# Grouped attention: keys and values kept in float32, low halves made by GpSimd

## What was changed

The keys (gc_kf) and values (gc_vf) of a unit are written by ScalarE in float32, and their high halves are views of the upper two bytes. The low halves of both are made by GpSimd from SBUF, where VectorE made them from PSUM, and TensorE's waits for a bank go by ScalarE's writes alone. The values have two buffers where they had four. VectorE folds the running maximum from 448 to 224 columns (single), TensorE transposes two blocks of it where it had four, and it spreads the result with transposes where it had matmuls. In TensorE's order the first group of values moves ahead of the transposes and the third group of squares ahead of the spreading. VectorE's variance and GpSimd's inverse come earlier too.

```diff
-VW = 258
-VIEWS = True
...
-        kh = env.sb(ctx, "gc_kh", [P, 2, NP], BF16)
+        kf = env.sb(ctx, "gc_kf", [P, 2, NP], F32)
         kl = env.sb(ctx, "gc_kl", [P, 2, NP], BF16)
-        vb = env.sb(ctx, "gc_vb", [P, GKV, NTT, VW], BF16)
+        vf = env.sb(ctx, "gc_vf", [P, 2, NTT, GD + 2], F32)
+        vl = env.sb(ctx, "gc_vl", [P, 2, NTT, GD], BF16)
...
+        m1 = env.z[:, 2, :][:, 0:QN]
+        kh = kf[:, :, :].bitcast(BF16).rearrange("p u (n w) -> p u n w", w=2)[:, :, :, 1]
+        vh = vf[:, :, :, :].bitcast(BF16).rearrange("p u t (d w) -> p u t d w", w=2)[:, :, :, :, 1]
...
@@ gpsimd
+            def key_low(p, g):
+                h = p[1] % 2
+                pool.wait_ge(k_hi, number(p) * NG + g + 1)
+                pool.tensor_tensor(kl[:, h, group(g)], kf[:, h, group(g)], kh[:, h, group(g)], ALU.subtract).then_inc(k_ready, 1)
+
+            def value_low(p, g):
+                h, at = p[1] % 2, slice(g * GT, (g + 1) * GT)
+                pool.wait_ge(v_hi, (number(p) + 1) * NG + g + 1)
+                pool.tensor_tensor(vl[:, h, at, :], vf[:, h, at, 0:GD], vh[:, h, at, 0:GD], ALU.subtract).then_inc(v_ready, 1)
 
             def step(w, s_, p):
                 if p:
                     for g in range(NG):
                         square_low(p, g)
+                        key_low(p, g)
+                    value_low(p, 0)
+                    inverse(p)
                 if s_:
                     low(s_, 0)
+                    low(s_, 1)
                 if p:
-                    inverse(p)
+                    value_low(p, 1)
                 if s_:
-                    low(s_, 1)
                     low(s_, 2)
+                if p:
+                    value_low(p, 2)
@@ tensor: keys, values, weigh, maxima, spread, step
-                    pe.wait_ge(v_ready, u * NG + g + 2)
+                    pe.wait_ge(v_hi, u * NG + g + 2)
                 else:
-                    pe.wait_ge(k_ready, u * NG + 1)
+                    pe.wait_ge(k_hi, u * NG + 1)
...
-                    pe.wait_ge(k_ready, u * NG + g + 2)
+                    pe.wait_ge(k_hi, u * NG + g + 2)
                 else:
-                    pe.wait_ge(v_ready, u * NG + 4)
+                    pe.wait_ge(v_hi, u * NG + 4)
...
-                    pe.wait_ge(v_ready, (u + 2) * NG)
+                    pe.wait_ge(v_ready, (u + 1) * NG)
...
-                        for i, (part, c, cols) in enumerate(((hi, 0, 129), (hi, 130, 128), (lo, 0, 129))):
-                            m = pe.matmul(ps[0:HQ, PV_BANK, f * 130:f * 130 + cols], part, vb[:, k, t, c:c + cols],
+                        values_hi, values_lo = vh[:, k % 2, t, 0:GD + 1], vl[:, k % 2, t, :]
+                        for i, (part, val) in enumerate(((hi, values_hi), (hi, values_lo), (lo, values_hi))):
+                            m = pe.matmul(ps[0:HQ, PV_BANK, f * 130:f * 130 + val.shape[-1]], part, val,
...
-                for j in range(4):
-                    m = pe.transpose(ps[0:HQ, MAX_BANK, j * P:(j + 1) * P], m2[:, j * HQ:(j + 1) * HQ], env.ident[:, :])
+                for j in range(2):
+                    m = pe.transpose(ps[0:HQ, MAX_BANK, j * P:(j + 1) * P], m1[:, j * HQ:(j + 1) * HQ], env.ident[:, :])
...
-                    m = pe.matmul(ps[:, MAX_BANK, f * HQ:(f + 1) * HQ], mt[:, f:f + 1].broadcast_to([HQ, P]),
-                                  env.ident[0:HQ, 0:HQ], start=True, stop=True)
+                    m = pe.transpose(ps[:, MAX_BANK, f * HQ:(f + 1) * HQ], mt[:, f:f + 1].broadcast_to([HQ, P]),
+                                     env.ident[0:HQ, 0:HQ])
...
                 if p:
                     keys(p, 2)
+                    values(p, 0)
                 if s_:
                     maxima(s_)
                 if p:
-                    values(p, 0)
...
                     squares(p, 0)
                     squares(p, 1)
+                    squares(p, 2)
...
                 if p:
-                    squares(p, 2)
                     values(p, 1)
@@ scalar
-                act.activation(kh[:, p[1] % 2, group(g)], src, ACT.Identity, bias=env.col("bk1", p[1])).then_inc(k_hi, 1)
+                act.activation(kf[:, p[1] % 2, group(g)], src, ACT.Identity, bias=env.col("bk1", p[1])).then_inc(k_hi, 1)
...
-                act.activation(vb[:, p[1], g * GT:(g + 1) * GT, 0:GD],
+                act.activation(vf[:, p[1] % 2, g * GT:(g + 1) * GT, 0:GD],
@@ vector
-            def keys(p, g):
-                v.wait_ge(k_hi, number(p) * NG + g + 1)
-                v.scalar_tensor_tensor(kl[:, p[1] % 2, group(g)], ps[:, BANK[g % 2], 0:wide(g)], env.col("bk1", p[1]),
-                                       kh[:, p[1] % 2, group(g)], ALU.add, ALU.subtract).then_inc(k_ready, 1)
-
-            def values(p, g):
-                v.wait_ge(v_hi, number(p) * NG + g + 1)
-                at = slice(g * GT, (g + 1) * GT)
-                v.tensor_tensor(vb[:, p[1], at, 130:VW], ps[:, BANK[(g + 1) % 2], :].rearrange("p (t d) -> p t d", t=GT),
-                                vb[:, p[1], at, 0:GD], ALU.subtract).then_inc(v_ready, 1)
...
-                    v.tensor_tensor(m2, pair, run, ALU.max).then_inc(mx_ready, 1)
+                    v.tensor_tensor(m2, pair, run, ALU.max).then_inc(m2_own, 1)
+
+            def single(unit):
+                u = number(unit)
+                v.wait_ge(m2_own, u + 1)
+                if not (isinstance(u, int) and u == 0):
+                    v.wait_ge(mt_ps, u)
+                v.tensor_tensor(m1, m2[:, 0:QN], m2[:, QN:2 * QN], ALU.max).then_inc(mx_ready, 1)
...
-                v.tensor_reduce(mt[:, :], ps[0:HQ, MAX_BANK, :].rearrange("p (h f t) -> p f h t", h=2, f=2),
-                                AX.XY, ALU.max).then_inc(mt_ready, 1)
+                v.tensor_reduce(mt[:, :], ps[0:HQ, MAX_BANK, 0:2 * P].rearrange("p (f t) -> p f t", f=2),
+                                AX.X, ALU.max).then_inc(mt_ready, 1)
```

More of the change, by code:

```diff
@@ L1688, in grouped_context @@
         one16 = env.sb(ctx, "gc_one16", [P, 1], BF16)
-        if not VIEWS:
-            ph = env.sb(ctx, "gc_ph", [P, 2, NTT, QN], BF16)
         sq = env.x_chan[:, :, :].rearrange("p k n -> p (k n)")[:, 0:NP]
         m2 = env.z[:, 0:2, :].rearrange("p t d -> p (t d)")[:, 0:2 * QN]
[L1694 to L1697, removed]
+        sqh = sq.bitcast(BF16).rearrange("p (n w) -> p n w", w=2)[:, :, 1]
+        m1 = env.z[:, 2, :][:, 0:QN]
         w32 = s[:, 0, :, :].rearrange("p t q -> p (t q)")[:, 0:2 * KD * GKV * GD].rearrange("p (n k e) -> p n k e", n=2, k=KD)
+        kh = kf[:, :, :].bitcast(BF16).rearrange("p u (n w) -> p u n w", w=2)[:, :, :, 1]
+        vh = vf[:, :, :, :].bitcast(BF16).rearrange("p u t (d w) -> p u t d w", w=2)[:, :, :, :, 1]
         def high_of(h, lo, hi, a, b):
-            if not VIEWS:
-                return ph[:, h, lo:hi, a:b]
             return s[:, h, lo:hi, :].bitcast(BF16).rearrange("p t (q w) -> p t q w", w=2)[:, :, a:b, 1]
@@ L1716, in grouped_context @@
         run_first, run_own = sem("run_first"), sem("run_own")
+        m2_own = sem("m2_own")
         mx_ready, mt_ps, mt_ready, mb_ps = sem("mx_ready"), sem("mt_ps"), sem("mt_ready"), sem("mb_ps")
-        d_ready, e_ready, p_hi, p_ready = sem("d_ready"), sem("e_ready"), sem("p_hi"), sem("p_ready")
+        d_ready, e_ready, p_ready = sem("d_ready"), sem("e_ready"), sem("p_ready")
         pv_ps, ro_ready, o_ready = sem("pv_ps"), sem("ro_ready"), sem("o_ready")
@@ L1775, in _ @@
             pool.memset(one16[:, :], 1.0)
-            pool.memset(kh[:, :, NS:], 0.0)
+            pool.memset(kf[:, :, NS:], 0.0)
             pool.memset(kl[:, :, NS:], 0.0)
             pool.memset(sq[:, NS:], 0.0)
-            if not VIEWS:
-                pool.memset(sqh[:, NS:], 0.0)
             pool.memset(sql[:, NS:], 0.0)
@@ L1785, in _ @@
             pool.wait_ge(m_loaded, 32)
-            for k in range(GKV):
-                m = pool.tensor_tensor(vb[:, k, :, 128:130], bcast(valid[:, :], 2, 2), bcast(valid[:, :], 2, 2), ALU.mult)
+            for h in range(2):
+                m = pool.tensor_tensor(vf[:, h, :, GD:GD + 2], bcast(valid[:, :], 2, 2), bcast(valid[:, :], 2, 2), ALU.mult)
             m.then_inc(ones_ready, 1)
@@ L1801, in low @@
                 lo, hi, h = n * CT, (n + 1) * CT, unit[1] % 2
-                pool.wait_ge(e_ready if VIEWS else p_hi, number(unit) * CH + n + 1)
+                pool.wait_ge(e_ready, number(unit) * CH + n + 1)
                 pool.tensor_tensor(pl[:, h, lo:hi, :], s[:, h, lo:hi, :], high_of(h, lo, hi, 0, QN),
                                    ALU.subtract).then_inc(p_ready, 1)
+            def key_low(p, g):
[6 more added lines that the diff above has]
+                pool.tensor_tensor(vl[:, h, at, :], vf[:, h, at, 0:GD], vh[:, h, at, 0:GD], ALU.subtract).then_inc(v_ready, 1)
             def step(w, s_, p):
@@ L1963, in _ @@
             act.sem_inc(ot_ready, 1)
+            act.sem_inc(v_hi, NG)
             act.sem_inc(o_ready, 1)
```

(19 more changed lines are left out.)

## The computation

```python
q = (hidden_states @ Wq + bq)            # 16 sequences of 56 tokens, 16 heads of 128
k = (encoder_hidden_states @ Wk + bk)    # 16 contexts of 1500 tokens, 4 heads of 128
v = (encoder_hidden_states @ Wv + bv)
q = _rmsnorm(q, qn_w)
k = _rmsnorm(k, kn_w)
scores = jnp.einsum('bhsd,bhed->bhse', q, k) * scale + attention_mask
probs = jax.nn.softmax(scores, axis=-1)
out = jnp.einsum('bhse,bhed->bhsd', probs, v) @ Wo
```

## Where the time went without the edit

| what | us |
|---|---|
| profiled execution, its own time | 2598.46 |
| its span in the trace | 2596.7 |
| PE, DVE, ACT, POOL busy in the span | 2265.9, 1794.7, 1187.5, 1142.2 |
| stretch 1300 to 2200 us, all in grouped_context: PE, DVE, ACT, POOL busy | 832.41, 706.49, 434.53, 473.48 |
| granted TensorE clock there | 0.99 |

### Its profile

One profiled execution on the slowest core, in us unless ns is written; L12 is line 12 of the kernel. 1 busy time (PEld: TensorE's weight loads), 2 busy tenths in 40 slices (PEclk: granted clock), 3 DMA queues, 4 the chain that ended last, 5 costly groups with the idle time before them and its releaser, 6 DMA issues. The chain is left out here.

```text
span 2596.7 us, 60962 instructions
## 1 busy us (share of the span) xinstructions
PE 2265.9 (87%) x24786; PEld 1731.6 (67%) x24786; DVE 1794.7 (69%) x3417; ACT 1187.5 (46%) x2108; POOL 1142.2 (44%) x951
## 2 busy tenths in 40 slices
PE   5988889998786969699898999999899899978997
PEld 4666677777443646477787777777777777755454
DVE  5898987777343558588787877878788788841434
ACT  5767767675112224354454454445445445420111
POOL 4333444331432223355455555545455445530563
PEclk9999999999897769899999999999999999988998
DMA  5535554552311000100000000000000000010441
GB/s 162 171 100 164 157 158 116 152 157 65 120 46 41 1 0 1 70 26 26 26 2 26 26 26 26 26 2 25 26 26 25 26 2 26 2 33 36 118 127 47
DMA packets 91223, 156.51 MB, mean 60 GB/s; under 512 B 14661, under 2 KB 70690, under 8 KB 90682
## 3 DMA queue, kind: packets, MB, share of 16 engines
q1 hardware_dynamic: 84794, 140.14, 17.6%
q0 software_dynamic: 6144, 12.30, 1.9%
HBM read 89.94 MB, written 25.58 MB: 44 GB/s over the span
## 5 line engine op out<-in xcount | busy, mean ns | idle before, releaser
L1803 POOL TENSOR_TENSOR gc_pl<-gc_s 128x896 bf16<-128x896 f32 x192 | 320.0, 1681 | 289.6 <-ACT gc_s L1992 289.6
L2061 DVE SCALAR_TENSOR_TENSOR gc_s<-ps,gc_rk,gc_mask 128x224 f32<-128x224 f32 x768 | 304.5, 444 | 122.3 <-PE ps L1867 105.1
L1792 POOL TENSOR_TENSOR gc_sql<-x_chan 128x512 bf16<-128x512 f32 (+1 forms) x192 | 196.1, 1021 | 298.6 <-ACT x_chan L1981 298.6
L1845 PE MATMUL ps<-gc_wh,gc_chl 128*128 128x128 bf16 x3072 | 285.8, 219 | 2.1 <-DVE gc_vb L2046 1.2
L1882 PE MATMUL ps<-gc_vb,gc_s 128*112 128x129 bf16 (+1 forms) x3072 | 283.9, 220 | 0.1
L1867 PE MATMUL ps<-qbuf,gc_kh 128*128 (+1 forms) x1536 | 247.7, 262 | 33.6 <-issue 21.9
L1981 ACT ACTIVATE x_chan<-ps,cols 128x512 f32<-128x512 f32 (+1 forms) x192 | 129.1, 672 | 322.4 <-PE ps L1833 322.4
L1882 PEld LDWEIGHTS ps<-gc_vb,gc_s 128*112 128x112 bf16 x3072 | 274.5, 130 | 0.5 <-POOL gc_pl L1803 0.2
L1882 PE MATMUL ps<-gc_vb,gc_pl 128*112 128x129 bf16 x1536 | 271.9, 219 | 0.0
L1845 PE MATMUL ps<-gc_wl,gc_chl 128*128 128x128 bf16 x1536 | 267.0, 219 | 0.0
L408 POOL TENSOR_TENSOR ll_cl<-ll_c,ll_ch 128x1000 bf16<-128x1000 f32 x48 | 107.6, 2241 | 352.6 <-ACT ll_ch L660 352.6
(11 more groups left out here) (250 smaller groups left out, 5783.8 us busy)
## 6 DMA issues: line engine op xcount, KB each, us to landing
ll_c<-in_ctx_t SPq DMA_DIRECT2D x48, 500.0 KB, 6.5
ll_kk<-ll_kh SPq DMA_DIRECT2D x384, 62.5 KB, 2.3
gc_chl<-ctx_split SPq DMA_DIRECT2D x32, 750.0 KB, 5.6
ll_kk<-ll_kl POOLq DMA_DIRECT2D x192, 62.5 KB, 2.3
ctx_split<-ll_ch SPq DMA_DIRECT2D x48, 250.0 KB, 6.1
ctx_split<-ll_cl SPq DMA_DIRECT2D x48, 250.0 KB, 6.2
e_wtb<-e_rows SPq DMA_DIRECT2D x24, 448.0 KB, 5.0
e_w<-in_w1b SPq DMA_DIRECT2D x8, 736.0 KB, 4.3
```

What stands on the lines that cost most here:

```text
L1792: pool.tensor_tensor(sql[:, group(g)], sq[:, group(g)], sqh[:, group(g)], ALU.subtract).then_inc(sq_ready, 1)
L1803: pool.tensor_tensor(pl[:, h, lo:hi, :], s[:, h, lo:hi, :], high_of(h, lo, hi, 0, QN), ALU.subtract).then_inc(p_ready, 1)
L1845: m = pe.matmul(ps[:, BANK[(g + 1) % 2], t % GT * GD:(t % GT + 1) * GD], chl[:, x, p1, c, t * P:(t + 1) * P], (wh, wl)[p2][:, 1, c, k * GD ...
L2061: m = v.scalar_tensor_tensor(s[:, k % 2, t, :].rearrange("p (a q) -> p a q", q=S), ps[:, SC_BANK[j % 2], o:o + QN].rearrange("p (a q) -> p ...
```

## Expected

TensorE was taken to bound the kernel, at 18.89 us a step over 64 steps. Taking off 1.4 us a step (0.89 + 0.3 + 0.2) gave 2598 - 64 x 1.4 = 2508 us, range 2488 to 2555 us.

## Timing with the edit

The edit saved 2.7% of the run time.

The changed kernel took 2525.84 us (median of 4; 2522.43 to 2530.55) against 2597.7 us for the kernel before. The ratio is 0.973, 95% interval 0.9713 to 0.9747: 72 us less.

What follows compares the result with a forecast made beforehand.

Steps and rivals of the forecast that it cites:

- a step set by GpSimd: Upper part of the forecast range: GpSimd rather than TensorE sets the step, at up to 18.2 us.
- TensorE sets the pace and a step falls by 1.4 us: TensorE's step of 18.89 us loses 0.89 + 0.3 + 0.2 = 1.4 us, 90 us over 64 steps.
- the values close the 0.89 us hole: Before the transposes of the maximum: over 1 us of value matmuls fills TensorE's 0.89 us wait for VectorE.
- VectorE's extra fold fits there too: VectorE's added fold of the running maximum fits inside the same 0.89 us hole.
- two transposes save 0.33 us of 0.65: TensorE's transposes of the maximum: four took 0.65 us, two should take 0.33 us.
- the spreading falls by 0.2 us: TensorE's spreading of the maximum: 0.68 us in four instructions becomes 0.4 to 0.5 us as two transposes.
- VectorE's relief gives only 0.1 us a step: VectorE loses six operations near 0.7 us each; only small bank waits go, perhaps 0.1 us a step.
- GpSimd stays just below TensorE: GpSimd's work rises from 10.4 to 16.5 us in a step of 17.4 us, about 1 us idle.
- The rival in which GpSimd becomes the limit: GpSimd's subtractions lengthen or its order makes it wait 2.5 us; step 19.1 us, about 2612 us; chance of slower 0.04.

## Review

### Why the prediction was right, and which step of it missed

The measured 72 us come from three sizes. Moving the low halves of keys and values from VectorE to GpSimd (with the squares, the variance and the inverse root made earlier) brought 43 us: with these alone the kernel took 2555.66 us. TensorE's new order, with the first values ahead of the transposes of the maximum, and the spreading by transposes brought 58 us more: without the fold the kernel took 2498.06 us. The fold then cost 28 us, which gives 2525.84 us. The main cause is that TensorE no longer waits at a PSUM bank for VectorE's subtraction, but only for ScalarE's write. This takes out short waits, and it lets 1.35 us of value matmuls stand in front of the wait for the maximum: in the kernel without the fold that wait, 0.89 us before, is gone. With the new order kept and the subtractions back at their old places on VectorE, the kernel took 2701.03 us, with 2.72 us of wait for one bank (the slow fold stood in front of that subtraction and is a part of it). How the 43 us divide between the banks and the earlier variance and inverse root was not measured.

That the time came out within 18 us of the forecast 2508 us is in part luck: about 0.7 us a step of waiting that should have gone stayed, and about 0.5 us a step of short waits that was not in the sum went. The upper part of the range had been meant for a step set by GpSimd, which is not what happened.

Point by point:

- That TensorE sets the pace and a step falls by 1.4 us: the sign and the cause were right, the size was 1.14 us (18.89 to 17.75 us), so 72 us and not 90. The time was inside the range of 2488 to 2555 us.
- That the values close the 0.89 us hole and "VectorE's extra fold fits there too": this is the step that failed. The fold took 1.13 us and a wait of 0.72 us stayed. The old wait of 0.89, less 1.35 for the values, plus 1.17 from the end of the last running maximum to the end of the fold, gives 0.71. With a fold of 0.39 us the same sum is below zero. The prediction put no price on the fold and did not ask what GpSimd does at that moment. The fold reads two operands from SBUF, and GpSimd's third subtraction of squares starts 0.10 us before it in a step read from the trace; the fold is as slow in most steps (the median of 64 is 1132 ns). With GpSimd held back the same fold took 0.39 us and the kernel 2502.41 us. With one operand left in PSUM it took 0.39 us too and the kernel 2485.01 us. The Trainium skill states this rule in SBUF — State Buffer, section "Who interferes with whom": "A DVE instruction with two SBUF inputs contends with a GpSimd instruction that reads SBUF", and the one that starts later is blocked. By that rule the traces agree: 1.13 us against 0.39 us, and the GpSimd operation behind the fold took 1.13 us where it takes 0.98 us without one.
- That two transposes save 0.33 us of 0.65: the trace has 0.40 us. But the time to the next part had held a wait for a bank of about 0.2 us; four transposes without it take 0.44 us, two take 0.26 us.
- That the spreading falls by 0.2 us: 0.28 us (0.52 to 0.24 us from start to next part; the forecast had started from 0.68 us, the busy time).
- That VectorE's relief gives only 0.1 us a step, named beside the sum and not in it: too small. The scores, the keys and the last values together lost 0.48 us, and the wait hidden in the transposes' time is another 0.2 us. They stood in gaps of 0.1 to 0.2 us. Not all of it is relief from the subtractions: the gap of 0.2 us in front of the third pair of scores ended with VectorE's scaling, which had itself waited for GpSimd's inverse root, and the change makes that root earlier.
- That GpSimd stays just below TensorE: right. Its rows add up to 16.6 us a step (16.5 forecast). It idled 105.6 of 900 us, some 2.1 us a mean step of 18.24 us, where about 1 us was forecast; an ordinary step of 17.75 us has one wait of 1.57 us. None of TensorE's waits in the stretch was for a result of GpSimd. The rival in which GpSimd becomes the limit did not come about.
- Left out were +0.12 us in the weighing and +0.08 us in the squares. The first came with every kernel that reads the values' high halves as a view of float32, two bytes out of four; that the view is the cause was not tested alone. The second is a short wait for VectorE: its reduction of the transposed maximum ends at 1504.76 us and the spreading starts at 1504.83, since no values stand between the transposes and the spreading any more; with the old order kept, the squares took 0.61 us.

### What to carry to other kernels

When work moves to GpSimd, or a small VectorE operation is added beside a busy GpSimd, look for VectorE operations that read both operands from SBUF and see in the timeline what GpSimd runs at their start; leaving one operand in PSUM cost one more operation here and brought 41 us, and letting GpSimd start later brought 23 us. Taking a reader off a PSUM bank can be worth most through the order of TensorE that it then allows, so try the move and the new order together: the move alone brought 43 us, both together (without the fold) 100 us, and the order without the move, with the subtractions at their old places behind the slow fold, was 175 us slower than with it. And add up the gaps of 0.1 to 0.2 us in the pacing engine's step: here some 0.7 us of them went, beside the one hole of 0.89 us that the profile names.

### What the runs showed of the hardware

- A VectorE maximum of 224 float32 columns with both operands in SBUF took 391 ns (median) with GpSimd held back until it was done, and 1132 ns (median) when a GpSimd subtraction of 476 columns, 0.98 us long, had started just before. With one operand in PSUM it took 387 ns in the same place.
- A hole can be followed by a lower clock. With the values moved back, TensorE idled 2.05 us in a step, and the granted clock behind it was 0.68 and 0.71 in two stretches, which made 2.75 us of work take 3.82 us. Over 900 us the granted clock was 0.92. With the subtractions on VectorE a hole of 2.72 us was followed, in a step read from the trace, by values at a granted clock of 1.00 (1.35 us), and over 900 us the clock was 0.97. What tells the two cases apart stays open.
- GpSimd made 13 operations a step and was busy 88% of the stretch (794.38 of 900 us), and its subtractions of 896 and 512 columns took 1676 and 1037 ns, as at 53% (1681 and 1041 ns).
